# Another layout of the keys in a chained attention kernel: whole blocks by half of the array, fewer and larger loads, two queues

### Which function is being tuned?

```python
for c in range(NUM_NOD):
    q = ew[c, 0] * (nodes[in_q] @ We[eq] + be[eq])
    k = ew[c, 1] * (nodes[in_k] @ We[ek] + be[ek])
    v = ew[c, 2] * (nodes[in_v] @ We[ev] + be[ev])
    o = _mha(q, k, v, Wq[c], Wk[c], Wv[c], Wo[c])
    nodes[c] = act_w[c] * o + q
...
q, k = _rope(q, k)
attn = jax.nn.softmax(jnp.einsum('bhqd,bhkd->bhqk', q, k) * scale, axis=-1)
y = jnp.einsum('bhqk,bhkd->bhqd', attn, v)
```

### What does the change do?

Each block of 512 keys was loaded in two halves of 256, one for each half of the array, with one DMA for each term and half. Now blocks 0 and 1 lie whole in the lower half and blocks 2 and 3 in the upper, with one DMA for each term. Preparation takes the blocks in the order 0, 2, 1, 3; the last two are issued by ScalarE's queue. In the rotary preparation the low parts are computed on Pool, formerly on VectorE. The order of values follows the order of keys, and one projection of values runs six steps earlier.

```diff
@@ -34,7 +34,7 @@
 NBLK = N // BLK
 QT = BLK // P
 HALF = P // 2
-KEYS = BLK // 2
+KEY_ORDER = (0, 2, 1, 3)
 SLOT = N // 2
 SLOTS = 8
 HEADS = 4
@@ -67,7 +67,7 @@
 TERMS = {"nas": ((HIGH, HIGH, 0), (LOW, HIGH, 16), (HIGH, LOW, 35)),
          "rot": ((HIGH, HIGH, 0), (LOW, HIGH, 8), (HIGH, LOW, 16), (LOW, LOW, 24))}
 QUERIES_IN = {kind: 16 * 2 * (len(terms) + 1) for kind, terms in TERMS.items()}
-KEYS_IN = {kind: 16 * 2 * len(terms) for kind, terms in TERMS.items()}
+KEYS_IN = {kind: 16 * len(terms) for kind, terms in TERMS.items()}
 
 
 
@@ -107,7 +107,7 @@
 def tokens_of(quad):
 
     half, c = score_of(quad)
-    return QT * (c // 2) + 2 * half + c % 2
+    return TILES // 2 * half + c
 
 
 def maximum_of(j):
@@ -151,7 +151,7 @@
             self.jobs[0, 22] = ("wt", c + 1, 0)
             self.jobs[0, 30] = ("wc", c + 1, 0)
         if (c, b) == (1, 0):
-            self.jobs[0, 26] = ("v", 1, NBLK - 1)
+            self.jobs[0, 20] = ("v", 1, NBLK - 1)
         if c + 1 < NODES and b < NBLK - 1:
             self.jobs[1, 10] = ("k", c + 1, b + (b > 0))
         if c + 1 < NODES and b == 0:
@@ -208,13 +208,13 @@
         return [(name, b) for b in range(NBLK)]
 
     finish = [("fold", 0, NBLK - 1), ("turn", 0, NBLK - 1), ("out", 0, NBLK - 1)]
-    nas = [("wt", 0), ("q1", 0), ("wc", 0), ("q2", 0)] + over_blocks("k") + over_blocks("v")
+    nas = [("wt", 0), ("q1", 0), ("wc", 0), ("q2", 0)] + [("k", b) for b in KEY_ORDER] + over_blocks("v")
     plan += [Prep("nas", 0, 0, nas), Serial("nas", 0, 0, [("rows", 0, 0)])]
     for c in range(NODES):
         for b in range(NBLK):
             plan.append(Body("nas", c, b, (c * NBLK + b) * NAS_HEADS // HEADS))
     plan.append(Serial("nas", NODES - 1, ROT_GROUP, finish))
-    rot = [("q1", 0), ("q2", 0)] + [(name, b) for b in range(NBLK) for name in ("k1", "k2")] + over_blocks("v2")
+    rot = [("q1", 0), ("q2", 0)] + [(name, b) for b in KEY_ORDER for name in ("k1", "k2")] + over_blocks("v2")
     plan += [Prep("rot", 0, len(nas), rot), Serial("rot", 0, ROT_GROUP, [("rows", 0, 0)])]
     for b in range(NBLK):
         plan.append(Body("rot", 0, b, ROT_GROUP + b * ROT_HEADS // HEADS))
@@ -444,6 +444,22 @@
         engine, count = ENDS[job]
         eng.wait_ge(S["job_read_act"] if engine == "act" else S["job_read_dve"], count)
 
+    def prepared(kind, i):
+
+        before = 0 if kind == "nas" else 3 - i % 2
+        return prep_sent[i % 2], 16 * (before + i // 2 + 1)
+
+    def stage_keys(queue, kind, node, b, source, semaphore):
+
+        d, heads = dims[kind], heads_of[kind]
+        first = node % 2 * SLOTS if kind == "nas" else 0
+        slots = kst[:, first * SLOT:(first + heads) * SLOT].bitcast(F32).rearrange("p (h n) -> p h n", n=SLOT)
+        at = b % 2 * BLK
+        for _, part, row in TERMS[kind]:
+            at_row = HALF * (b // 2) + row
+            queue.dma_start(slots[at_row:at_row + d, :, at:at + BLK],
+                            rows_of("k", part, d, slice(0, heads), source, source + BLK)).then_inc(S[semaphore], 16)
+
     def slot_at(group, head):
 
         return (group % STACKS * HEADS + head) * BLK
@@ -527,27 +543,15 @@
                 load(qst[row:row + M_ROWS, at:at + HEADS * BLK].bitcast(F32).rearrange("p (h n) -> p h n", n=BLK),
                      rows_sent[group % 2].rearrange("(r h) n -> r h n", h=HEADS), "max_rows_in")
 
-        def stage_keys(kind, node, at, source, semaphore=None):
-
-            d, heads = dims[kind], heads_of[kind]
-            first = node % 2 * SLOTS if kind == "nas" else 0
-            slots = kst[:, first * SLOT:(first + heads) * SLOT].bitcast(F32).rearrange("p (h n) -> p h n", n=SLOT)
-            for half in range(2):
-                c0 = source + half * KEYS
-                for _, part, row in TERMS[kind]:
-                    at_row = HALF * half + row
-                    load(slots[at_row:at_row + d, :, bass.ds(at, KEYS)],
-                         rows_of("k", part, d, slice(0, heads), c0, c0 + KEYS), semaphore or f"{kind}_k_in")
-
         def stage_prepared(kind, i):
 
-            before = 0 if kind == "nas" else 3 - i % 2
-            sp.wait_ge(prep_sent[i % 2], 16 * (before + i // 2 + 1))
+            sp.wait_ge(*prepared(kind, i))
             if i == 0:
                 sp.wait_ge(S["nothing_in"], 16)
                 stage_queries(kind, ROT_GROUP * (kind == "rot"))
             else:
-                stage_keys(kind, 0, (i - 1) * KEYS, (i - 1) * BLK, None if i <= NBLK // 2 else "late_keys_in")
+                b = KEY_ORDER[i - 1]
+                stage_keys(sp, kind, 0, b, b * BLK, f"{kind}_k_in")
 
         for x in PLAN:
             kind = x.kind
@@ -583,18 +587,17 @@
                     load(col[:, FB:FB + FC], A["wi_b"].rearrange("(c p) -> p c", p=P), "mlp_in",
                          allow_slow_non_contiguous=True)
                     sp.wait_ge(S["pads_ready"], ROT_PADS)
-                splits = [x.at["q2", 0]] + [x.at["k" if kind == "nas" else "k2", b] for b in range(NBLK)]
+                splits = [x.at["q2", 0]] + [x.at["k" if kind == "nas" else "k2", b] for b in KEY_ORDER]
                 for i, n in enumerate(splits):
                     if kind == "nas":
                         sp.wait_ge(prep_free[n % 4], n // 4 + 1)
                     else:
                         sp.wait_ge(S["prep_parts_ready"], i + 1)
-                    c0 = (i - 1) * BLK if i else 0
-                    sp.dma_start(scratch["k" if i else "q"][:, :, c0:c0 + BLK].rearrange("t p n -> p t n"),
-                                 prep_parts[i][:, :, :]).then_inc(prep_sent[i % 2], 16)
-                    if i:
+                    b = KEY_ORDER[i - 1] if i else 0
+                    sp.dma_start(scratch["k" if i else "q"][:, :, b * BLK:(b + 1) * BLK].rearrange("t p n -> p t n"),
+                                 prep_parts[b + 1 if i else 0][:, :, :]).then_inc(prep_sent[i % 2], 16)
+                    if 1 <= i <= 3:
                         stage_prepared(kind, i - 1)
-                stage_prepared(kind, NBLK)
                 stage_queries(kind, ROT_GROUP * (kind == "rot") + 1)
                 continue
 
@@ -614,7 +617,7 @@
                 sp.wait_ge(S["nas_k_in"], KEYS_IN["nas"] * (2 + NBLK * (node - 1) + b))
                 sp.wait_ge(S["parts_ready"], split + 1)
                 send_parts("k", split)
-                stage_keys("nas", node, b * KEYS, 0)
+                stage_keys(sp, "nas", node, b, 0, "nas_k_in")
 
             for i in range(x.groups):
                 g = x.first + i
@@ -746,6 +749,11 @@
                     pool.memset(dst, value).then_inc(S["pads_ready"], 1)
                     pads += 1
                     pool.wait_ge(S["pads_ready"], pads)
+                for i in range(1 + NBLK):
+                    two = prep_parts[KEY_ORDER[i - 1] + 1 if i else 0]
+                    pool.wait_ge(S["prep_high_ready"], 1 + NBLK + i + 1)
+                    pool.tensor_tensor(two[:, 1, :], rot_sums[i % 2], two[:, 0, :], ALU.subtract) \
+                        .then_inc(S["prep_parts_ready"], 1)
             if isinstance(x, Serial) and x.jobs[0][0] == "rows":
                 group_split(x.first)
             if not isinstance(x, Body):
@@ -912,6 +920,9 @@
                         dst = v_nas[:, x.node % 2, QT * b:QT * (b + 1), :, 0:NAS_DIM]
                         act.activation(dst, bank.rearrange("p (t h d) -> p t h d", t=QT, d=NAS_DIM), ACT.Copy) \
                             .then_inc(prep_free[n % 4], 1)
+                for i in (3, 4):
+                    act.wait_ge(*prepared(kind, i))
+                    stage_keys(act, kind, 0, KEY_ORDER[i - 1], KEY_ORDER[i - 1] * BLK, "late_keys_in")
                 continue
             if isinstance(x, Serial):
                 if x.jobs[0][0] == "rows":
@@ -1315,7 +1326,7 @@
                     if kind == "nas" and x.b == 0 and i == 0 and x.node and s == 4:
 
                         wait_read(pe, job_named("v", x.node, NBLK - 1 - (x.node == 1)))
-                    if kind == "nas" and (x.node, x.b, i, s) == (1, 0, 0, 28):
+                    if kind == "nas" and (x.node, x.b, i, s) == (1, 0, 0, 22):
                         wait_read(pe, job_named("v", 1, NBLK - 1))
                     score_tile(kind, n)
                     if ahead < end_of(g):
@@ -1670,17 +1681,16 @@
                                 .then_inc(prep_free[n % 4], 1)
                             dve.wait_ge(prep_free[n % 4], n // 4 + 1)
                             total = rot_sums[sums_done % 2]
+                            need(dve, S["prep_parts_ready"], sums_done - 1)
                             dve.tensor_tensor(total, rot_a, rot_b, ALU.add).then_inc(S["prep_sum_ready"], 1)
                             sums_done += 1
                             dve.wait_ge(S["prep_sum_ready"], sums_done)
-                        dve.wait_ge(S["prep_high_ready"], splits + 1)
-                        if kind == "rot":
```

(8 more changed lines are left out.)

### Where does the old version spend its time?

One profiled execution on the slowest core, in us unless ns is written; L12 is line 12 of the kernel. 1 busy time (PEld: TensorE's weight loads), 2 busy tenths in 40 slices (PEclk: granted clock), 3 DMA queues, 4 the chain that ended last, 5 costly groups with the idle time before them and its releaser, 6 DMA issues.

```text
span 3525.1 us, 51495 instructions
## 1 busy us (share of the span) xinstructions
PE 3257.5 (92%) x19084; PEld 1330.3 (38%) x19084; DVE 2801.2 (79%) x5007; ACT 2373.2 (67%) x4576; POOL 203.5 (6%) x445
## 2 busy tenths in 40 slices
PE   7967999999999999999999999999955999999996
PEld 3443333333333333333333333333323333333334
DVE  4247888888888888888888888888746799999944
ACT  2321777777777777777777777777840687877781
POOL 3400000000000000000000000000000000000000
PEclk7565999999999999999999999999985799999997
DMA  0013322122211222122212212101013010101000
GB/s 21 1 34 56 57 43 44 27 43 45 44 38 26 57 42 40 21 57 42 44 28 51 49 32 43 28 21 25 13 43 90 10 22 16 22 16 22 16 3 13
DMA packets 91089, 118.29 MB, mean 34 GB/s; under 512 B 16563, under 2 KB 50867, under 8 KB 90198
## 3 DMA queue, kind: packets, MB, share of 16 engines
q1 hardware_dynamic: 90838, 114.99, 16.4%
HBM read 82.96 MB, written 31.99 MB: 33 GB/s over the span
## 4 chain that ended last, share of the span: by engine, by line
PE 73%; DMA 7%; DVE 7%; issue 6%; ACT 4%; SPq 3%; POOL 0%; DVEq 0%; POOLq 0%; ACTq 0%
PE ps L1203 26%; PE ps L1219 24%; PE ps L1187 12%; DMA qst<-nothing 4%; DVE row_max L1580 3%; SPq L461 3%; ACT big L941 2%; DMA parts_q<-parts 2%; PE ps L1153 2%; PE ps L1051 2%; PE ps L1039 1%; PE ps L1128 1%; PE ps L1071 1%; DMA parts_k<-big 1%; ACT ob L877 1%
## 5 line engine op out<-in xcount | busy, mean ns | idle before, releaser
L1580 DVE TENSOR_REDUCE row_max<-ps 128x1 f32<-128x512 f32 x4096 | 2545.1, 683 | 375.5 <-PE ps L1187 333.5
L941 ACT ACTIVATE big<-ps 128x512 f32<-128x512 f32 x4096 | 2119.4, 607 | 554.0 <-PE ps L1203 550.1
L1187 PE MATMUL ps<-kst,qst 51*128 51x512 f32 (+1 forms) x4096 | 1554.0, 467 | 64.3 <-DMA kst<-parts_k 61.0
L1203 PE MATMUL ps<-qst,kst 51*128 51x512 f32 (+1 forms) x4096 | 1295.6, 432 | 79.1 <-DMA qst<-nothing 40.2
L1219 PE MATMUL ps<-big,vst 128*17 128x512 f32 x8192 | 1102.1, 610 | 3.6 <-ACT big L941 1.8
L1203 PEld LDWEIGHTS ps<-qst,kst 51*128 51x128 f32 (+1 forms) x4096 | 687.2, 189 | 1007.9 <-DVE row_max L1580 627.6
L1187 PEld LDWEIGHTS ps<-kst,qst 51*128 51x128 f32 (+1 forms) x4096 | 709.8, 192 | 446.0 <-ACT big L941 327.1
L1219 PEld LDWEIGHTS ps<-big,vst 128*17 128x17 f32 x8192 | 136.3, 95 | 264.6 <-ACT big L941 132.9
L823 ACT ACTIVATE ob<-ps 12x512 f32<-12x512 f32 x64 | 37.5, 587 | 158.6 <-PE ps L1174 158.6
L1521 DVE TENSOR_REDUCE big<-ps 128x4 f32<-128x512 f32 x64 | 41.2, 686 | 117.7 <-PE ps L1040 117.7
L730 POOL TENSOR_TENSOR parts<-t_tmp,parts 128x512 f32<-128x512 f32 x43 | 55.1, 1281 | 1293.0 <-ACT parts L852 1293.0
(11 more groups left out here) (185 smaller groups left out, 1188.0 us busy)
## 6 DMA issues: line engine op xcount, KB each, us to landing
qst<-parts_q SPq DMA_DIRECT2D x288, 128.0 KB
kst<-parts_k SPq DMA_DIRECT2D x176, 128.0 KB, 5.0
parts_q<-parts SPq DMA_DIRECT2D x28, 512.0 KB, 2.7
parts_k<-parts SPq DMA_DIRECT2D x20, 512.0 KB, 2.8
qst<-parts_q SPq DMA_DIRECT2D x128, 64.0 KB
parts_k<-big SPq DMA_DIRECT2D x8, 512.0 KB, 8.0
qst<-nothing SPq DMA_DIRECT2D x128, 24.0 KB
qst<-rows_sent SPq DMA_DIRECT2D x128, 24.0 KB
```

Of the source, the lines that this page charges most:

```text
L941: act.activation(probs[:, n % KEPT, :], turn_bank(TURN_OF["score", n]), ACT.Exp, scale=float(dims[kind]) ** -0.5).then_inc(S["exp_done"], 1)
L1187: pe.matmul(turn_bank(TURN_OF["max", j]), qst[rows_at, q0:q0 + P], kst[rows_at, k0:k0 + BLK], start=True, stop=True).then_inc(S["tile_read ...
L1203: pe.matmul(turn_bank(TURN_OF["score", n]), kst[rows_at, k0:k0 + P], qst[rows_at, q0:q0 + BLK], start=True, stop=True).then_inc(S["st_read ...
L1580: dve.tensor_reduce(row_max[:, g % 2, to:to + 1], turn_bank(TURN_OF["max", j]), AX.X, ALU.max) \
```

### What were the times without the change?

| | |
|---|---|
| median of three runs | 3547.49 us (3524.15 to 3568.12) |
| the profiled execution | 3526.89 us, span 3525.1 us |
| TensorE busy | 3257.5 us (92%) |
| VectorE busy | 2801.2 us (79%) |
| ScalarE busy | 2373.2 us (67%) |
| Pool busy | 203.5 us (6%) |
| chain that ended last | PE 73%, DMA 7%, DVE 7%, issue 6%, ACT 4%, SyncE's queue 3% |

### What did the forecast say?

The prediction took TensorE's score and maximum tiles to bound most of the span, VectorE's row maxima close behind. Savings of 7 us and 12 us, 19 in all, took 3547 to 3528 us, range 3498 to 3553 us.

### Did it help?

New time over old: 1.0113, so slower.

| | before | after |
|---|---|---|
| median of the paired comparison, 20 runs each | 3532.24 us (3516.63 to 3568.12) | 3569.27 us (3552.45 to 3600.9) |
| span of the profiled execution | 3525.1 us | 3590.7 us |
| first preparation, first write to DRAM until the late keys are there | 37.3 us | 44.8 us |
| rotary preparation, the same | 47.1 us | 79.6 us |
| waits of TensorE's matmuls for keys (waits of its weight loads not counted) | 61.0 us | 105.6 us |

The kernel is 1.13% slower: ratio 1.0113, 95% interval 1.0090 to 1.0136. That is under the 2% mark, yet clear of the noise, and outside the range that was forecast. The two preparations grew by 7.5 and 32.5 us, 40.0 us together; 1.13% of 3532 us is also 40 us. The two profiled executions lie further apart than that, 65.6 us: the one after took 3592.53 us, well above its median.

A forecast was written before the change was run, and what follows sets the result against it.

The forecast's parts named there:

- Its starting point, 3547 us: Whole kernel: the time before the change, from which the prediction subtracted 19 us to reach 3528 us.
- the DMA share is only 0.54 and the issuing binds: Rotary preparation: half as many loads save 6 us at the second block, some 6 us at late ones: 12 us.
- a quarter of the key traffic's time, 7 us: First preparation: transfers bind; key loads' packets double in size and halve in number, saving 7 of 32 us, all on the path.
- The row maxima that follow the late keys: First preparation: 56 row maxima of 33.58 us follow only after the late keys, so the whole saving is on the path.
- Low parts on Pool: Rotary preparation: low parts each take longer on Pool but leave VectorE's chain; nothing counted.
- The feared delay of the maxima's rows in the steady stretch: Steady stretch: larger loads filling fewer partitions delay rows behind them, 4 us at 20 key blocks, 3608 us; slower chance 0.03.

### Why was the prediction wrong?

The prediction took 19 us off the kernel: 7 us in the first preparation, from larger packets, and 12 us in the rotary one, from fewer loads to issue. Measured were 7.5 and 32.5 us more, 1.13% in all. Its starting point, 3547 us, was the median of three runs; over 20 runs the kernel before takes 3532.24 us, so that even the forecast of 3528 us was only 4 us below it.

**Main cause.** The change makes each key load twice as large, 256 KB instead of 128 KB, and in the rotary layer a load fills only 8 partitions side by side. Queued behind one another, the large loads ran at 45 to 60 GB/s in many slices, and the work behind them waited: the last block's write to DRAM took 32.09 us to land instead of 8.75, the last key load 25.77 instead of 6.70. The rotary preparation grew from 47.1 to 79.6 us, and TensorE waited for it. With the loads halved and nothing else undone it took 57.0 or 56.4 us (halved by keys or by heads). With the loads left whole and only their 8 rows put on every fourth partition, for keys and queries, it took 41.9 us, the same 7.97 MB moving at 190 instead of 100 GB/s, and the kernel came back to the time of before (ratio 1.0002, 0.9966 to 1.0038). This is shown. It takes both, the size and the neighbouring partitions: in the kernel before, loads of 128 KB onto eight neighbouring partitions, with those of the queries, ran at 191 GB/s in the last 12 us of the same preparation.

The Trainium skill's page "SBUF — State Buffer", section "Door 1: The DMA port swizzle", says that four neighbouring partitions share a DMA port of about 27 GB/s, so that eight reach two ports. Its figures would give an estimate of 54 GB/s for one such load. The trace agrees: 45 to 60 GB/s in the slow slices with the rows side by side, about 200 with the rows four apart, which reach eight ports by the same section. The 191 GB/s of the smaller loads is above what one load could reach by that estimate.

**The step that failed: "the DMA share is only 0.54 and the issuing binds".** Issuing did shrink as forecast, for the second block from 12.12 to 6.48 us and for the late keys from 12.27 to 2.96 us, and none of it came off the preparation. Issuing was not what bound; the transfers were, and a slow issue was the queue waiting for them. The share of 0.54 to 0.58 was read as room. It was half of the engines, full: eight or nine packets are under way most of the time, and the share stays near one half whether they carry 52 or 200 GB/s. It does not say how fast they are.

By the Trainium skill's page "DMA: Bandwidth & Descriptors", section "Why a DMA increments its semaphore by 16 and not by 1", a transfer whose outermost dimension is 8 is split over 8 engines; the share of about 0.5 in the rotary stretch agrees.

**The first preparation: "a quarter of the key traffic's time, 7 us" saved.** That the transfers bind there held, but fewer and larger packets did not make them faster: it went from 37.3 to 44.8 us, the opposite sign. Putting the late keys back on SyncE's queue ahead of the next group's queries gave 3.3 us; splitting the loads gave 1.9 us by keys and 2.8 us by heads; both together 5.2 of the 7.5 us. The other 2.3 us are open. Spreading the rows was not tried in this layer, where a load fills 16 partitions, so it is not shown that neighbouring partitions are the cause there too.

**What the forecast left out: the order.** SyncE, freed of the late keys, issued the next group's queries ahead of them (from 2687.07 us; the late keys followed on ScalarE's queue from 2694.52 us). With order and queue put back alone the rotary preparation became 6.6 us shorter, and on top of split loads 9.5 us (57.0 to 47.5 us). Whether the order or the second queue costs this was not separated. Issue time, which the second queue was to save, was not what was missing.

**What held.** The row maxima that follow the late keys are the path: 33.59 us after, 33.58 before. Low parts on Pool cost nothing in the path: with only layout, block order and Pool left, the rotary preparation took 47.5 us. The feared delay of the maxima's rows in the steady stretch did not come: the waits of SyncE's queue for them went from 92.5 to 101.3 us in 64, and TensorE waited 2.6 us for such rows in all. Its reason was off as well: a single load fills as many partitions as before (8 or 16); only all the loads of one block together fill half as many.

**What stays open.** Why halving a load helps although its partitions stay the same was only argued: with shorter loads the engines stand at different terms at the same time, and so write to more partitions together.

### What carries over to other kernels?

Read the GB/s beside the DMA share: here a share of one half stood for 52 GB/s and for 200, and was never room. Before loads are merged into larger ones, see how many partitions one of them fills and whether they are side by side; spreading the rows over the partitions shortened the rotary preparation more than any choice of size, queue or order. Before the time of issuing is counted as a cost, see whether equal loads take equal time: 5.99 us for eight and 12.12 us for the next eight meant waiting. When work moves to another queue, ask what the freed queue sends ahead of it.

### What did the runs show of the hardware that was not expected?

VectorE's sum of two SBUF operands, which ran beside Pool's subtraction of two in the rotary preparation, took longer: 1.08 us, where before, with the subtraction on VectorE itself, it took 0.69 us. The first of the five sums after the change, with no Pool instruction beside it, took 0.69 us too. The slow one below ends 0.54 us after Pool's instruction. The timelines of the kernel before, then of the kernel after:

```profile
2645.33 0.69 DVE L1673 TENSOR_TENSOR big<-big 128x512 f32<-128x512 f32 x1
```

```profile
2666.30 1.27 POOL L755 TENSOR_TENSOR big<-big 128x512 f32<-128x512 f32 x1 [1.29 <-ACT big L916]
...
2667.03 1.08 DVE L1685 TENSOR_TENSOR t_tmp<-big 128x512 f32<-128x512 f32 x1
```

The Trainium skill's page "SBUF — State Buffer", section "Who interferes with whom", says of such a pair that VectorE's second input goes through a read interface shared with GpSimd; these rows agree.

TensorE's clock came back later in some of the kernels. In the profiled executions the rest of the kernel after the rotary keys were there took 837.5 us before and 848.6 us after the change. The granted clock 108 to 136 us after that point was 1.00 before and 0.70 after (columns as in the first windows; before, then after):

```profile
2795.60:2823.60 28.00, 27.39 (x166) 10.46 (x159) 25.46 (x44) 20.67 (x41) 2.94 (x4) 1.00 0.07 12
```

```profile
2850.10:2878.10 28.00, 27.45 (x130) 10.82 (x132) 19.80 (x34) 16.52 (x32) 0.00 (x0) 0.70 0.13 21
```

TensorE had stood nearly still before both, and longer in the second; part of that stretch ran at the lower level of 1.2 GHz. The length of the stall alone does not decide it: the kernel with half of the heads in each load had 848.8 us there with a preparation of only 56.4 us, the one with 256 keys in each 837.4 us with 57.0 us. These 11.4 us are more than the difference of their profiled totals (3550.1 and 3540.6 us), though their preparations agree. Each figure is one execution, so it stays open whether the kernel or the execution decides.
